# A decoder layer with routed experts: the reads of the routed rows move from ScalarE's queue to SyncE's

## The diff under test

SyncE reads the rows of all 71 blocks. Before, it read six, and ScalarE read block c+6 at the end of its step for block c. SyncE reads a block as soon as the block that was in its slot eight blocks before has been weighted (`s_y`): blocks 0 to 17, then the eight pad stores, then 18 to 29, then, behind the waits for the late table, for all routed rows and for the pads, the others. ScalarE loses its reads, their waits and the wait for `s_tab` ahead of its first expert step. VectorE copies the first block's `w1` one attention step sooner, in the step of tile B-2 ahead of `add_result`. TensorE turns the late table after its step 13 in place of 11, and VectorE copies it to `block_tab` after its step 13 in place of 11; where VectorE makes the table is the same.

```diff
-        LEAD = 6
+        PADS_AT = 18
+        ROWS_TO = BLOCKS
...
+        def read_rows(eng, h, c):
+
+            n = U * h + c
+            slot = c % U
+            if c >= U:
+                eng.wait_ge(s_y, n + 1 - U)
+            first = eng.value_load(table_at(1, n), min_val=0, max_val=E * CAP)
+            eng.dma_start(got[:, slot, :], sent[bass.ds(first, P), :]).then_inc(s_got[slot], 16)
...
             sp.wait_ge(s_tab, 1)
             for t in range(4):
                 sp.wait_ge(s_sent[t], 16 * TOPK * len(range(t, EARLY_TILES, 4)))
-            for i in range(LEAD):
-                first = sp.value_load(table_at(1, i), min_val=0, max_val=E * CAP)
-                sp.dma_start(got[:, i, :], sent[bass.ds(first, P), :]).then_inc(s_got[i], 16)
+            for c in range(PADS_AT):
+                read_rows(sp, 0, c)
             send_pads(sp, range(E))
+            for c in range(PADS_AT, EARLY):
+                read_rows(sp, 0, c)
+            sp.wait_ge(s_tab, 2)
+            for t in range(4):
+                sp.wait_ge(s_sent[t], 16 * TOPK * B // 4)
+            sp.wait_ge(s_padsent, 16 * (E + 1))
+            turns = (ROWS_TO - EARLY) // U
+            with sp.Fori(0, turns) as h:
+                for c in range(EARLY, EARLY + U):
+                    read_rows(sp, h, c)
+            for c in range(EARLY + U * turns, ROWS_TO):
+                read_rows(sp, 0, c)
...
                     normalise(h, c)
+                    if isinstance(h, int) and c == B - 2:
+                        nc.vector.wait_ge(s_moe_w, 16 * B)
+                        expert_dve(0, -2, first_cols)
                     add_result(h, c)
...
-        LOOP_BLOCKS_FROM = EARLY - LEAD + 1
+        LOOP_BLOCKS_FROM = 25
...
-            turns = (BLOCKS - LEAD - LOOP_BLOCKS_FROM) // U
+            turns = (BLOCKS - 2 - LOOP_BLOCKS_FROM) // U
...
         def expert_act(h, c, _):
...
-            if isinstance(h, int) and c + LEAD == EARLY:
-                nc.scalar.wait_ge(s_tab, 2)
-                for t in range(4):
-                    nc.scalar.wait_ge(s_sent[t], 16 * TOPK * B // 4)
-                nc.scalar.wait_ge(s_padsent, 16 * (E + 1))
-            if c >= 0 and block_there(h, c, LEAD):
-                read_rows(h, c, LEAD)
...
-            for c in (9, 10, 11):
+            for c in (9, 10, 11, 12, 13):
                 expert_pe(0, c, None)
             table_pe()
-            expert_steps(pe, expert_pe, 12)
+            expert_steps(pe, expert_pe, 14)
...
-            act.wait_ge(s_tab, 1)
             expert_act(0, -2, None)
...
-            dve.wait_ge(s_moe_w, 16 * B)
-            expert_dve(0, -2, cols)
+            cols = first_cols
             expert_dve(0, -1, cols)
...
             expert_dve(0, 11, cols)
+            expert_dve(0, 12, cols)
+            expert_dve(0, 13, cols)
             dve.wait_ge(s_blockT, 1)
...
-            expert_steps(dve, expert_dve, 12)
+            expert_steps(dve, expert_dve, 14)
```

More of the change, by code:

```diff
@@ L1107, in build @@
         ALL = 16
+        first_cols = {}
         def block_there(h, c, lead):
@@ L1136, in expert_pe @@
                 nc.tensor.transpose(p_gotT[c % 2], got[:, (c + 2) % U, 0:P], ident).then_inc(s_gTraw, 1)
[L1138 to L1146, removed]
         def expert_act(h, c, _):
@@ L1329, in _ @@
             steps = {c: kinds[1][3](0, c) for c in range(B - 1, B + 4)}
-            cols = {}
-            dve.wait_ge(s_moe_w, 16 * B)
-            expert_dve(0, -2, cols)
+            cols = first_cols
             expert_dve(0, -1, cols)
```

## The computation

```python
x = x + attn(layernorm(x)); x = x + xattn(layernorm(x), ctx)
xn = layernorm(x)
probs = softmax(xn @ gate_w)                 # 8 experts
topw, topi = top_k(probs, 2); topw = topw / topw.sum(-1, keepdims=True)
out = x + sum_e weight_e * (gelu(xn @ w1[e]) @ w2[e])      # w1: 128x512, w2: 512x128
```

## Baseline

| | before |
|---|---|
| median of three runs, us | 550.11 |
| profiled execution, us | 553.26 |
| its span in the trace, us | 551.5 |
| mean granted TensorE clock | 0.967 of full speed |
| busy: TensorE matmul / weight load | 480.2 us (87%) / 399.0 us (72%) |
| busy: VectorE / ScalarE / GpSimd | 377.9 / 337.7 / 310.2 us |
| 65 reads of rows on ScalarE's queue, 66.0 KB each | 1.9 us from issue to landing |

### Profiler output for the unedited kernel

The page is one execution under the profiler, slowest core; times in us unless marked ns, Lnnn a source line. Parts: engine busy times, 40 slices in busy tenths (PEclk is TensorE's granted clock), DMA queues, the critical chain, the costliest instruction groups (busy, mean ns, idle before and its releaser), DMA issues.

```text
span 551.5 us, 30486 instructions
## 1 busy us (share of the span) xinstructions
PE 480.2 (87%) x11885; PEld 399.0 (72%) x11885; DVE 377.9 (69%) x1332; ACT 337.7 (61%) x981; POOL 310.2 (56%) x417
## 2 busy tenths in 40 slices
PE   2689999999998898989999999897969999999920
PEld 2456777777776676767777777666969999999920
DVE  5457888888886544767777677975776666666626
ACT  3367677777786765868788888775433444444400
POOL 2435445445544533467787777664777555555524
PEclk9999999999999989989999999997999999999985
DMA  8211111111111000011111011121223222222139
GB/s 237 77 47 57 45 53 57 56 43 52 57 58 42 14 13 13 12 34 48 31 37 35 29 44 33 37 63 28 66 82 107 74 70 72 62 62 70 55 140 328
DMA packets 40806, 35.02 MB, mean 64 GB/s; under 512 B 6413, under 2 KB 37263, under 8 KB 40736
## 3 DMA queue, kind: packets, MB, share of 16 engines
q1 hardware_dynamic: 26192, 20.29, 11.9%
q0 software_dynamic: 4320, 8.53, 4.7%
q10 hardware_dynamic: 10224, 5.23, 4.2%
HBM read 18.61 MB, written 11.68 MB: 55 GB/s over the span
## 4 chain that ended last, share of the span: by engine, by line
PE 76%; DVE 10%; issue 7%; DMA 2%; POOL 2%; DVEq 1%; ACT 1%; SPq 0%; ACTq 0%; POOLq 0%
PE p_probsT L562 11%; PE p_scores L1121 10%; PE p_att_bank L552 8%; PE p_scores L445 7%; PE p_qk L1130 5%; PE p_probsT L1130 5%; PE p_scores L490 4%; PE p_v_bank L515 4%; PE p_scores L438 4%; PE p_att_bank L500 3%; PE p_qk L457 3%; PE p_qk L466 2%; PE p_v_bank L531 2%; PE p_att_bank L864 2%; DVE x L337 1%
## 5 line engine op out<-in xcount | busy, mean ns | idle before, releaser
L691 POOL TENSOR_TENSOR k_heads<-qk,consts 128x512 f32<-128x512 f32 x64 | 66.9, 1045 | 96.7 <-DVE qk L753 59.3
L1197 POOL DMA_INDIRECT expert_results<-weighted,result_at x71 | 74.5, 1050 | 51.5 <-DVE weighted L1185 40.0
L589 ACT COPY probsT<-p_probsT 128x512 f32<-128x512 f32 x128 | 75.5, 590 | 24.8 <-PE p_probsT L562 24.3
L792 DVE TENSOR_REDUCE shift<-p_scores 128x8 bf16<-128x512 f32 (+1 forms) x128 | 73.9, 618 | 22.1 <-PE p_scores L445 21.8
L1154 ACT ACTIVATE hidden<-p_scores 128x512 f32<-128x512 f32 x71 | 42.4, 597 | 68.6 <-PE p_scores L1121 67.7
L562 PE MATMUL p_probsT<-consts,probs 128*128 128x128 f32 x512 | 81.9, 284 | 0.5 <-ACT probsT L589 0.2
L1121 PE MATMUL p_scores<-gotT,w_now 128*128 128x128 f32 x568 | 76.2, 278 | 5.3 <-ACT gotT L1157 3.2
L595 ACT ACTIVATE probs<-p_scores 128x512 f32<-128x512 f32 x128 | 77.8, 609 | 0.2 <-PE p_scores L490 0.2
L932 POOL DMA_INDIRECT sent_rows<-row,slot_u x64 | 64.8, 1013 | 16.8 <-issue 15.1
L1121 PEld LDWEIGHTS p_scores<-gotT,w_now 128*128 128x128 f32 x568 | 69.6, 193 | 6.3 <-ACT gotT L1157 3.8
L648 ACT COPY values<-p_v_bank 32x128 f32<-32x128 f32 x256 | 68.5, 267 | 2.2
(11 more groups left out here) (147 smaller groups left out, 965.5 us busy)
## 6 DMA issues: line engine op xcount, KB each, us to landing
got<-sent_rows ACTq DMA_DIRECT2D x65, 66.0 KB, 1.9
swapped<-raw SPq DMA_DIRECT2D x64, 64.0 KB, 1.9
w<-w_in SPq DMA_DIRECT2D x32, 128.0 KB, 2.3
back<-expert_results SPq DMA_DIRECT2D x8, 512.0 KB, 6.7
ctxT<-ctxT_in SPq DMA_DIRECT2D x32, 64.0 KB, 2.0
out<-x SPq DMA_DIRECT2D x8, 256.0 KB, 5.3
x<-x_in SPq DMA_DIRECT2D x4, 448.0 KB, 9.3
expert_results<-weighted,result_at POOLq DMA_INDIRECT x71, 2.4
```

The source lines that it names most:

```text
L589: nc.scalar.copy(probsT[:, 4 * half:4 * half + 4, :], p_probsT[:, :].rearrange("p (m q) -> p m q", q=P)).then_inc(s_pT, 1)
L691: nc.gpsimd.tensor_tensor(k_heads[:, :, BLK:], qk[:, 1:2, :].to_broadcast([P, G, P]), cv(C_HEAD, G).unsqueeze(2).to_broadcast([P, G, P]), ...
L792: nc.vector.tensor_reduce(shift[:, half * 8:half * 8 + 8], p_scores[:, half * 8:half * 8 + 8, low:WIN], AX.X, ALU.max).then_inc(s_max, 1)
L1197: nc.gpsimd.indirect_dma_start(out=results, out_offset=bass.IndirectOffsetOnAxis(ap=result_at[:, slot:slot + 1], axis=0), in_=weighted[:, ...
```

## Measured

Faster: a run takes 0.51% less time than it did.

The changed kernel takes 548.73 us, the kernel before 552.45 us on the same chips (medians of 20 runs each). The ratio is 0.9949, 95% interval 0.9925 to 0.9972: 2.8 us are won, between 1.5 and 4.1. It is taken from fast runs alone, since an execution now and then is some per cent slower at a lower clock; the medians of all runs lie 3.7 us apart. The profiled execution took 548.91 us, with a span of 547.1 us and a mean granted clock of 0.976 (before 553.26, 551.5 and 0.967).

What follows compares the result with a forecast made beforehand. From the late table's turning on, TensorE alone was taken to bind, so only its earlier idle time could be won: 1.5 + 0.4 + 1 + 1.5 + 0.5, about 5 us, cut to 4, giving 546.0 us, between 541.5 and 550.5.

Steps and rivals of the forecast that it cites:

- The bound: From the turning of the late table on, TensorE alone binds the expert blocks, busy 20.00 of 20 us; reads cost nothing there.
- The pause ahead of the first block's product: First block's product waits 2.07 us for its copied weights; copied earlier, it starts up to 1.5 us sooner.
- ScalarE's issue of a read in that chain: Between ScalarE's first copies and the last tiles' attention no read is issued, taking 0.37 us out, summed as 0.4.
- The fall of the clock behind the pause: Clock of 0.50 for 5 us behind the first pause; a shorter pause may save about 2 us, even odds, so 1.
- The later table: TensorE waits 2.8 us for the table's last operation; turned two blocks later, 1.5 us of it is won.
- The forecast's reservation: At the late table, VectorE makes the table and also copies the next weights, so only 1.5 of 2.8 us counted.
- TensorE's waits put down to ScalarE's copies of the transposed rows: Four waits, 3.2 us in all, for transposes copied by ScalarE; freed of its reads, 0.5 us is won.
- the way to a slower time: SyncE's reads behind eight pad stores and the late wait come late for some three blocks, 1.87 us each: about 556 us.
- 1 had been taken off: VectorE, pacing the blocks up to the table, swallows part of the first pieces: about 5 us becomes 4 us.

## Looking back

### Why the prediction came out on the right side and too large

The forecast was a gain of about 4 us, from 550.11 us (the median of three runs) to 546 us. The gain is 2.8 us (ratio 0.9949, 0.9925 to 0.9972), and the time 548.73 us lies in the stated range. In this comparison the kernel before took 552.45 us, from which 546 us would have been 6.5 us less. The direction was right, the size too large.

**The main cause** of the gain is the earlier copy of the first block's weights. It goes into a place where VectorE waited for TensorE, and TensorE's pause ahead of the first block's product falls from 2.07 to 0.55 us. With that copy put back and the rest of the change kept, the kernel loses its whole gain (1.0008 of the time before, 0.9977 to 1.0039); with the reads on SyncE alone it has none either (0.9994, 0.9956 to 1.0033). The copy is needed but was not shown to be enough: as the only change it gave 0.9975 (0.9941 to 1.0008), as in both its traces the clock fell at a later wait. Part of its worth is the clock: in a trace where the clock stayed up behind the full pause (the reads on SyncE alone), block 11 starts only 1.2 us later than in the changed kernel, where the kernel before is 3.5 us later. Of what is won, 2.24 us are given back by SyncE's eight pad stores, which stand between the reads of blocks 17 and 18.

**The bound**, TensorE alone from the turning of the late table on, was read rightly: it is busy for 20.00 of 20 us with and without the change, and where the reads are issued costs nothing there. Only the stretch ahead of it moved.

**The pause ahead of the first block's product, counted at 1.5 us.** Measured: 2.07 to 0.55 us, 1.52 us. This step held, as TensorE could start once the first block's transposed rows were there.

**ScalarE's issue of a read in that chain, counted at 0.4 us.** Held: with the earlier copy and the reads on ScalarE the second block's product starts 5.33 us after the first's, with the reads on SyncE 4.86 us, 0.47 us less. Only this one read stood in a chain: at block 16 the difference is still 0.48 us.

**The fall of the clock behind the pause, counted at 1 us as even odds on 2.** In two traces it was 1.8 us: from the first block's product to the third's it took 9.24 us before, with the clock at 0.50, and 7.44 us with the earlier copy as the only change and the clock at 1.00. The clock stayed at 1.00 there in all eight traces with the earlier copy. But without it a pause of 2.07 or 2.08 us was followed by 0.50 for nearly 7 us in the kernel before, by a fall half as long with the copy put back, and by no fall with the reads on SyncE alone. So few traces don't give the odds, and what decides was not settled. The Trainium skill says in "TensorE: Matmul & The Clock Gate", section "Part 1: The HAM clock gate", that the clock goes by how busy the array has been and that the watching runs freely, not from the kernel's start; by that rule the same pause may be followed by either level, and the three traces, of three kernels, agree with it; no run here shows it for one kernel.

**The later table, counted at 1.5 of the 2.8 us that TensorE waited for it.** The wait of 2.8 us went, and only 0.73 us of it was there by block 16. The next two products waited 1.06 and 0.59 us and start 0.10 us behind the end of VectorE's copies of their weights, as VectorE also made the table. The forecast's reservation named the right engine, but the term was twice too large. At the end not even the 0.73 us was left: with the table turned early again, block 17 starts no later, because the read behind the pads sets it.

**TensorE's waits put down to ScalarE's copies of the transposed rows, counted at 0.5 of 3.2 us.** This step failed: they are 0.95, 0.84, 0.74 and 0.69 us before and 0.96, 0.84, 0.74 and 0.70 us after, and two more have come. The name in the row misled. The timeline of the changed kernel at the first of them:

```profile
391.92 0.27 ACT L1172 COPY gotT<-p_scores 128x128 f32<-128x128 f32 x1 [0.41 <-PE p_scores L1161]
392.43 0.43 DVE L1184 COPY w_now<-w 128x512 f32 x1 [0.57 <-issue]
392.93 0.30 PEld L1146 LDWEIGHTS p_scores<-gotT,w_now 128*128 128x128 f32 x2 [1.02 <-ACT gotT L1172]
```

ScalarE's copy ends at 392.19 us, VectorE's copy of the weights at 392.86 us, and TensorE starts 0.07 us behind that. The engine that paces these blocks is VectorE, and taking the reads from ScalarE left the four waits as they were.

**The pad stores, which had no term in the sum.** This is the step that made the size wrong. The forecast had SyncE's single line of pads and reads only as the way to a slower time, with three blocks at 1.87 us. The trace of the kernel before had enough to see a pause coming:

```profile
411.14 8.14 SPq L344 DMA_DIRECT2D sent_rows<-pad_row  x8
```

Eight stores at 1.1 us are 9 us. In the new order they start once block 9 is weighted and the read of block 17 is issued, about 1 us, and the read of block 18 lands 1.9 us behind them: 12 us as an estimate from these rows, while in that trace TensorE takes up block 18 only 11.5 us after block 9 is weighted, at 424.52 and 413.01 us. Measured: the stores take 8.41 us, the read of block 18 follows at once, and TensorE waits 2.02 us; the lead over the kernel before drops from 4.27 to 2.03 us there. With the stores one read earlier the wait is 0.20 us, block 25 starts 1.55 us sooner, and the kernel takes 0.9926 of the time before (0.9891 to 0.9961, which overlaps the changed kernel's interval). Eight slots gave no lead at this point: the slot of block 17 came free with block 9 weighted, and the pads used up the time.

Added up from the traces: 1.52 for the pause, 0.47 for the issue, 1.80 for the clock, less 0.25 by block 11, where VectorE paces, make 3.54 us; 0.73 for the table and 2.24 lost at the pads leave 2.03 us, and 2.06 are found at the end. The 2.8 us timed hold that within their interval. That all but the pads comes to 4.27 us, close to the 4 forecast, is luck: the clock's term was too small, the table's and the copies' too large, and VectorE swallowed 0.25 us where 1 had been taken off.

What stays open: how much of the timed gain is the clock's, since it differs between executions of one kernel, in attention too; and why a kernel with all of the change but the moved reads, which is 0.8 to 1.9 us shorter from the first transpose on in three profiles, was not measured shorter (0.9969, 0.9940 to 0.9999). Its timed runs had a mean granted clock of 0.969, the changed kernel's 0.974, and all kernels that read on SyncE lie above all that read on ScalarE. Whether the moved reads keep the clock up somewhere was not settled: by themselves they came with 0.971 and no measured gain.

### What to carry to other kernels

A sequencer that takes over transfers from another takes them over into its own line: price what stands in that line, issue by issue, against the moment at which each transfer is needed, and put the result into the sum. Where a wait is put down to an engine, look at when that engine ended; if it was long before the start, look for the operand that ended just ahead of it. An operation that holds up the start of a stage is best put where its engine waits anyway, as the copy of 0.43 us here, which took 1.52 us out of the bottleneck's pause.

### What the runs showed of the hardware

A fall of TensorE's clock is no fixed price of a wait. Behind the same wait of 2.79 us for the table, the clock was 1.00 in the kernel before and in the changed kernel with the table turned early again, and it fell to 0.50 in both profiles of the kernel with the earlier copy alone (0.59 and 0.51 in the 5 us behind the wait), which gave back the 3 us that the copy had won.

A read of rows lands as fast from SyncE's queue as from ScalarE's, 1.8 against 1.9 us. The Trainium skill says in "DMA: Bandwidth & Descriptors", section "Issuing engines are not separate DMA queues", that transfers of all issuing engines run on the same DMA engines and that another issuer saves only the issue's time on the sequencer; the trace agrees, and here that time was 0.37 us in ScalarE's chain, paid for with a place behind eight issues of 1.09 us on SyncE.
